# Local attention: the values become the weights of the probability product, the row sums are inverted for every lane, and the rotation is summed before its transposes

## The diff under test

Three things are changed in the attention.

1. `weigh`: the values (64 columns of a head) are the weights and the transposed probabilities (128 queries) are streamed, so that the output comes out transposed, two heads of a pair on the two halves of the columns. ScalarE copies it to SBUF (`copy_o`). The transposes of the output are gone.
2. The inverse of the row sums is now needed along the other axis: VectorE inverts the sums, each repeated over the 64 lanes of its head (128x512, `invert_sums`), TensorE transposes that (`spread_linv`), and `normalise_o` multiplies the copy with it.
3. The two products of a rotation are added on VectorE (queries) and POOL (keys), and one transpose per pair of heads replaces two that accumulate.

```diff
 # TensorE
 def transpose_rotated(l, i, bank, done):
     for hp in range(HP):
-        for a in range(2):
-            mm = pe.matmul(bank[:, hp * P:(hp + 1) * P], rot[:, i, a, hp * P:(hp + 1) * P],
-                           ident[:, :], start=(a == 0), stop=(a == 1), is_transpose=True)
+        mm = pe.transpose(bank[:, hp * P:(hp + 1) * P], rot[:, i, 0, hp * P:(hp + 1) * P], ident[:, :])
 def weigh(l, t, a):
-    pe.wait_ge(oTlo_ready, n)
+    pe.wait_ge(o_copied, n)
...
-    for i in range(4):
-        h = 4 * a + 2 * (i % 2) + i // 2
+    for j in range(2):
+        hp = 2 * a + j
         for b in range(2):
-            mm = pe.matmul(ps[7][:, h * HD:(h + 1) * HD], pT[:, a, i, b, :],
-                           values[:, value_slot(l, t - 1 + b), h * HD:(h + 1) * HD], start=(b == 0), stop=(b == 1))
+            for half in range(2):
+                h = 2 * hp + half
+                mm = pe.matmul(ps[7][half * HD:(half + 1) * HD, hp * P:(hp + 1) * P],
+                               values[:, value_slot(l, t - 1 + b), h * HD:(h + 1) * HD],
+                               pT[:, a, 2 * half + j, b, :], start=(b == 0), stop=(b == 1))
-def transpose_o(l, t):
-    pe.wait_ge(on_ready, q_before(l, t) + 1)
+def spread_linv(l, t):
+    pe.wait_ge(linv_ready, q_before(l, t) + 1)
     for hp in range(HP):
-        mm = pe.transpose(ps[7][:, hp * P:(hp + 1) * P], onorm[:, hp * P:(hp + 1) * P], ident[:, :])
+        mm = pe.transpose(linv_bank(t)[:, hp * P:(hp + 1) * P], linv[:, hp * P:(hp + 1) * P], ident[:, :])
 def step(l, t):
+    if t > 1:
+        pe.wait_ge(q_hi, q_before(l, t) + 1)
+        pe.wait_ge(q_lo, q_before(l, t) + 1)
+        spread_linv(l, t - 1)
     score(l, t, 0)
     score(l, t, 1)
     project_k(l, t + 1)
+    if t > 1:
+        pe.wait_ge(on_ready, q_before(l, t - 1) + 1)
     project_q(l, t + 1)
-    if t > 1:
-        transpose_o(l, t - 1)
...
 # last step of a layer, TensorE
+    spread_linv(l, t - 1)       # ahead of score(l, t, 0)
-    transpose_o(l, t - 1)
...
-    transpose_o(l, t)
+    pe.wait_ge(hid_ready, l * NG * NM + 1)
+    spread_linv(l, t)
 # VectorE
 def rotate(l, t, i, src, n, turned, done):
...
-    ins.then_inc(done, 1)
+    ins.then_inc(turned, 1)
+    dve.wait_ge(turned, n + 1)
+    dve.tensor_tensor(rot[:, i, 0, :], rot[:, i, 0, :], rot[:, i, 1, :], ALU.add).then_inc(done, 1)
+def invert_sums(l, t):
+    n = q_before(l, t)
+    dve.wait_ge(exped, 8 * n + 8)
+    dve.wait_ge(linv_spread, n)
+    dve.reciprocal(linv[:, :].rearrange("p (h d) -> p h d", h=H),
+                   lsum[:, t % 2, :].unsqueeze(2).to_broadcast((P, H, HD))).then_inc(linv_ready, 1)
 def normalise_o(l, t):
-    dve.wait_ge(exped, 8 * n + 8)
-    dve.reciprocal(linv[:, :], lsum[:, t % 2, :]).then_inc(linv_ready, 1)
-    dve.wait_ge(linv_ready, n + 1)
-    dve.wait_ge(pv_done, 2 * n + 2)
-    dve.tensor_tensor(onorm (128x512), ps[7], linv[:, :].unsqueeze(2).to_broadcast((P, H, HD)), ALU.mult)
+    dve.wait_ge(linv_spread, n + 1)
+    dve.wait_ge(o_copied, n + 1)
+    dve.tensor_tensor(onorm[:, :, :], oraw[:, :, :],
+                      linv_bank(t)[:, :].rearrange("p (h t) -> p h t", h=HP), ALU.mult).then_inc(on_ready, 1)
 def split_oT(l, t):        # reads onorm in SBUF instead of ps[7]
...
 def step(l, t):
...
     if t + 2 < T:
         split_hT(l, t + 2)
+    invert_sums(l, t)
     split_q(l, t + 1)
     split_k(l, t + 1)
 # last step of a layer, VectorE
-    normalise_o(l, t)
-    gate(l, 0, 0)
+    invert_sums(l, t)
+    gate(l, 0, 0)
+    normalise_o(l, t)
 # ScalarE: at the head of a step, ahead of the exponentials
+def copy_o(l, t):
+    act.wait_ge(pv_done, 2 * n + 2)
+    act.wait_ge(on_ready, n)
+    act.activation(oraw[:, :, :], ps[7][:, :].rearrange("p (h t) -> p h t", h=HP), ACT.Copy).then_inc(o_copied, 1)
 # POOL
 def rotate_keys(l, t):
...
-    ins.then_inc(k_prod, 1)
+    ins.then_inc(k_turned, 1)
+    pool.wait_ge(k_turned, n + 1)
+    pool.tensor_tensor(rot[:, 1, 0, :], rot[:, 1, 0, :], rot[:, 1, 1, :], ALU.add).then_inc(k_prod, 1)
```

More of the change, by code:

```diff
@@ L178, in program @@
         lsum = sb("lsum", [P, 2, H])
-        linv = sb("linv", [P, H])
-        onorm = sb("onorm", [P, INNER])
+        linv = sb("linv", [P, INNER], over="spare")
+        oraw = sb("oraw", [P, HP, P], over="spare", skip=INNER)
+        onorm = sb("onorm", [P, HP, P])
         oT = sb("oT", [P, 2, HP, P], F32R)
@@ L264, in program @@
         q_squared, q_summed, q_clipped, q_inverted = sems("q_squared q_summed q_clipped q_inverted")
-        q_prod, khat_ready, k_prod, qT_ps, kT_ps, q_hi, q_lo, k_hi, k_lo = sems(
-            "q_prod khat_ready k_prod qT_ps kT_ps q_hi q_lo k_hi k_lo")
+        q_turned, q_prod, khat_ready, k_turned, k_prod, qT_ps, kT_ps, q_hi, q_lo, k_hi, k_lo = sems(
+            "q_turned q_prod khat_ready k_turned k_prod qT_ps kT_ps q_hi q_lo k_hi k_lo")
         scored, maxed, bias_ready, exped, pT_ps, pTA_ready, pTB_ready, pv_done = sems(
             "scored maxed bias_ready exped pT_ps pTA_ready pTB_ready pv_done")
-        linv_ready, on_ready, oT_ps, oT_ready, oTlo_ready, wo_done, x_attn = sems(
-            "linv_ready on_ready oT_ps oT_ready oTlo_ready wo_done x_attn")
+        linv_ready, linv_spread, o_copied, on_ready, oT_ready, oTlo_ready, wo_done, x_attn = sems(
+            "linv_ready linv_spread o_copied on_ready oT_ready oTlo_ready wo_done x_attn")
         ffn_stats, ffn_moments, ffn_var, ffn_rstd, hn_ready, hnT_ps, hnT_ready, hnT_hi, hnT_lo0, hnT_lo1 = sems(
@@ L317, in v_bank, with linv_bank @@
             return ps[6] if t else ps[1]
+        def linv_bank(t):
+            return ps[4] if t + 1 < T else ps[5]
         def xT_bank(k, i):
@@ L694, in copy_pT @@
                 ins.then_inc((pTA_ready, pTB_ready)[a], 1)
+            def copy_o(l, t):
[3 more added lines that the diff above has]
+                act.activation(oraw[:, :, :], ps[7][:, :].rearrange("p (h t) -> p h t", h=HP), ACT.Copy).then_inc(o_copied, 1)
             def step(l, t):
+                if t > 1:
+                    copy_o(l, t - 1)
                 exps(l, t, 0)
@@ L751, in _ @@
                     step(l, t)
+                copy_o(l, T - 2)
                 copy_hnT(l, 0)
@@ L760, in _ @@
                 act.wait_ge(pv_done, 2 * q_before(l, T - 1) + 1)
-                for m in range(NM):
+                gelu(l, 0, 0)
+                copy_o(l, T - 1)
+                for m in range(1, NM):
                     gelu(l, 0, m)
@@ L952, in weigh @@
                 pe.wait_ge((pTA_ready, pTB_ready)[a], n + 1)
-                pe.wait_ge(oTlo_ready, n)
+                pe.wait_ge(o_copied, n)
                 if a == 0:
                     pe.wait_ge(v_ready, kv_before(l, t) + 1)
-                for i in range(4):
-                    h = 4 * a + 2 * (i % 2) + i // 2
+                for j in range(2):
+                    hp = 2 * a + j
                     for b in range(2):
-                        mm = pe.matmul(ps[7][:, h * HD:(h + 1) * HD], pT[:, a, i, b, :],
-                                       values[:, value_slot(l, t - 1 + b), h * HD:(h + 1) * HD], start=(b == 0), stop=(b == 1))
+                        for half in range(2):
[3 more added lines that the diff above has]
+                                           pT[:, a, 2 * half + j, b, :], start=(b == 0), stop=(b == 1))
                 mm.then_inc(pv_done, 1)
-            def transpose_o(l, t):
-                pe.wait_ge(on_ready, q_before(l, t) + 1)
+            def spread_linv(l, t):
+                pe.wait_ge(linv_ready, q_before(l, t) + 1)
                 for hp in range(HP):
-                    mm = pe.transpose(ps[7][:, hp * P:(hp + 1) * P], onorm[:, hp * P:(hp + 1) * P], ident[:, :])
-                mm.then_inc(oT_ps, 1)
+                    mm = pe.transpose(linv_bank(t)[:, hp * P:(hp + 1) * P],
+                                      linv[:, hp * P:(hp + 1) * P], ident[:, :])
+                mm.then_inc(linv_spread, 1)
             def project_out(l, t):
@@ L1271, in split_oT @@
                 n = q_before(l, t)
-                dve.wait_ge(oT_ps, n + 1)
-                dve.tensor_copy(oT[:, 0, :, :], ps[7][:, :].rearrange("p (h t) -> p h t", h=HP)).then_inc(oT_ready, 1)
+                dve.wait_ge(on_ready, n + 1)
+                dve.tensor_copy(oT[:, 0, :, :], onorm[:, :, :]).then_inc(oT_ready, 1)
                 dve.wait_ge(oT_ready, n + 1)
-                dve.tensor_tensor(oT[:, 1, :, :], ps[7][:, :].rearrange("p (h t) -> p h t", h=HP),
-                                  f32(oT[:, 0, :, :]), ALU.subtract).then_inc(oTlo_ready, 1)
+                dve.tensor_tensor(oT[:, 1, :, :], onorm[:, :, :], f32(oT[:, 0, :, :]), ALU.subtract).then_inc(oTlo_ready, 1)
             def sum_squares(l, n, half, squared, summed, clipped):
@@ L1292, in sum_q, with rotate @@
                 sum_squares(l, q_before(l, t), 1, q_squared, q_summed, q_clipped)
-            def rotate(l, t, i, src, done):
```

(22 more changed lines are left out.)

## The computation

```python
def rotary_xpos(q, k):
    ...
    q = q * cos * scale + rotate_half(q) * sin * scale
    k = k * cos / scale + rotate_half(k) * sin / scale
    return (q, k)
...
q = l2norm(q) * qs
k = l2norm(k) * ksc
q, k = rotary_xpos(q, k)
# local_attention: each window sees itself and the window before it
sim = jnp.einsum('bhwid,bhwjd->bhwij', bq, bk)
attn = jax.nn.softmax(jnp.where(mask, -big, sim), axis=-1)
out = jnp.einsum('bhwij,bhwjd->bhwid', attn, bv)
x = x + out.reshape(b, n, 512) @ wo          # 8 heads of 64
```

## The kernel as it stood

| | before |
|---|---|
| time, median of three runs | 342.48 us |
| the profiled execution: its own time | 340.17 us |
| the profiled execution: span of the slowest core | 338.4 us |
| PE busy (matmul) | 302.3 us, 89% |
| PEld busy (weight load) | 260.7 us, 77% |
| DVE busy (VectorE) | 206.2 us, 61% |
| ACT busy (ScalarE) | 151.0 us, 45% |
| POOL busy (GpSimd) | 163.5 us, 48% |
| chain that ended last, by engine | PE 65%, DVE 16%, ACT 7%, issue 4%, DMA 3%, POOL 3% |

### Its profile

The page is one execution under the profiler, slowest core; times in us unless marked ns, Lnnn a source line. Parts: engine busy times, 40 slices in busy tenths (PEclk is TensorE's granted clock), DMA queues, the critical chain, the costliest instruction groups (busy, mean ns, idle before and its releaser), DMA issues.

```text
span 338.4 us, 5386 instructions; the slowest of 8 cores (326.0 to 338.4 us)
## 1 busy us (share of the span) xinstructions
PE 302.3 (89%) x1944; PEld 260.7 (77%) x1944; DVE 206.2 (61%) x534; ACT 151.0 (45%) x349; POOL 163.5 (48%) x156
## 2 busy tenths in 40 slices
PE   0893795969999999999998999999999989997996
PEld 0662763756979798798997999788888878896995
DVE  2258877854546382868277745355848497667561
ACT  1468232434736282736433251282828283922120
POOL 2227802590766749252045248349494946023550
PEclk9996798776888888888886888889999999999899
DMA  6898300000000000023001000160000000000101
GB/s 159 213 344 285 99 1 0 1 3 0 1 2 8 2 0 10 1 54 143 10 11 59 2 0 0 55 195 2 1 10 0 10 0 11 0 10 8 33 1 47
DMA packets 9777, 15.11 MB, mean 45 GB/s; under 512 B 1470, under 2 KB 8267, under 8 KB 9752
## 3 DMA queue, kind: packets, MB, share of 16 engines
q1 hardware_dynamic: 9464, 14.62, 14.1%
q0 software_dynamic: 288, 0.16, 0.4%
HBM read 13.63 MB, written 0.66 MB: 42 GB/s over the span
## 4 chain that ended last, share of the span: by engine, by line
PE 65%; DVE 16%; ACT 7%; issue 4%; DMA 3%; POOL 3%; SPq 1%; POOLq 0%; ACTq 0%; DVEq 0%
PE ps L959 12%; PE ps L1025 11%; PE ps L891 10%; PE ps L908 6%; PE ps L974 5%; PE ps L1035 5%; PE ps L937 4%; ACT probs L683 4%; PE ps L947 3%; DMA xq<-x_seq 3%; PE ps L927 2%; DVE rowmax L1340 2%; PE ps L853 1%; PE ps L966 1%; PE ps L814 1%
## 5 line engine op out<-in xcount | busy, mean ns | idle before, releaser
L466 POOL TENSOR_TENSOR rn<-ssum,minus_half 128x8 f32<-128x8 f32 x21 | 35.0, 1668 | 42.4 <-DVE ssum L1285 42.2
L683 ACT ACTIVATE probs<-ps,negmax,rn 128x256 f32<-128x256 f32 x80 | 44.1, 567 | 22.8 <-DVE negmax L1344 22.5
L891 PE MATMUL ps<-attn_hi_sb,xT 128*128 128x512 f32 x128 | 49.6, 446 | 0.0
L535 POOL TENSOR_TENSOR hidl<-hid,hidh 114x256 fp32r<-114x256 f32 (+3 forms) x24 | 21.1, 878 | 54.3 <-DVE hidh L1432 54.3
L1340 DVE TENSOR_REDUCE rowmax<-ps 128x2 f32<-128x512 f32 x40 | 27.4, 684 | 27.4 <-PE ps L937 27.4
L959 PE MATMUL ps<-values,pT 128*128 128x64 f32 x320 | 41.7, 290 | 0.5 <-ACT pT L692 0.5
L959 PEld LDWEIGHTS ps<-values,pT 128*128 128x128 f32 x320 | 41.1, 209 | 1.0 <-ACT pT L692 1.0
L891 PEld LDWEIGHTS ps<-attn_hi_sb,xT 128*128 128x128 f32 x128 | 27.7, 217 | 6.5
L1025 PE MATMUL ps<-hnTh,w_hi 128*114 128x256 f32 (+3 forms) x96 | 31.9, 332 | 0.5 <-DVE hnTl L1419 0.5
L1025 PE MATMUL ps<-hnTh,w_lo 128*114 128x256 f32 (+3 forms) x96 | 30.9, 322 | 0.0
L1025 PE MATMUL ps<-hnTl,w_hi 128*114 128x256 f32 (+3 forms) x96 | 30.9, 321 | 0.0
(11 more groups left out here) (160 smaller groups left out, 706.6 us busy)
## 6 DMA issues: line engine op xcount, KB each, us to landing
attn_w<-wqkv SPq DMA_DIRECT2D x2, 1536.0 KB, 15.2
w_flat<-w SPq DMA_DIRECT2D x2, 1364.0 KB
w_in<-w SPq DMA_DIRECT2D x2, 570.0 KB
xq<-x_seq SPq DMA_DIRECT2D x2, 512.0 KB, 7.7
attn_w<-wo SPq DMA_DIRECT2D x2, 512.0 KB, 10.4
rows<-rows SPq DMA_DIRECT2D x1, 769.0 KB
xw<-xw SPq DMA_DIRECT2D x1, 768.0 KB, 9.5
state<-x_own SPq DMA_DIRECT2D x1, 768.0 KB, 17.4
```

The lines of the kernel that those rows point to most:

```text
L466: pool.tensor_tensor(rn[:, t % 2, c], ssum[:, c], minus_half[:, 0:H], ALU.pow).then_inc(inverted, 1)
L535: pool.tensor_tensor(hidl[0:MW[m], m, 0:width], hid[0:MW[m], m, 0:width], f32(hidh[0:MW[m], m, 0:width]), ALU.subtract).then_inc(hid_lo, 1)
L683: act.activation(probs[:, a, i, :], ps[2 * a + i // 2][:, (i % 2) * D:(i % 2 + 1) * D], ACT.Exp, scale=rn[:, t % 2, H + h:H + h + 1], bias ...
L891: mm = pe.matmul(bank[:, :], xT[:, a, c, at:at + P], wqkv_s[b][:, c, i * INNER:(i + 1) * INNER], start=(c == n == 0), stop=(c == DC - 1 an ...
```

## Measured

Slower: a run takes 4.0% more time than it did.

| | before | after |
|---|---|---|
| first measurement, median | 342.39 us | 357.11 us |
| ratio, first measurement | | 1.040, 95% interval 1.026 to 1.053 |
| second measurement, on another chip, median | 331.54 us | 355.17 us |
| ratio, second measurement | | 1.069, 95% interval 1.061 to 1.077 |
| the profiled execution: its own time, span of the slowest core | shown above | 354.88 us, 353.1 us |

The change makes the kernel slower. The medians are over all runs, and the ratios only over those that a lower granted clock did not set apart from the others of the same kernel; the second ratio compares like with like, since in the first measurement six cores of the kernel before were granted a clock of only 0.87 to 0.88 in the profiled execution (0.95 to 0.96 on the other two, whose spans were 329.3 and 326.0 us).

The account below looks back on a forecast made before the run. The prediction took TensorE as the limit before and VectorE, behind the wide reciprocal, after: eight steps cost 12 us, less 1.5 us for steps with a slower TensorE clock, giving 353 us, 8 in 10 between 339 and 360.

Parts of the forecast that it names:

- a cost per element: VectorE's reciprocal: 8.25 ns for each further element, so 4.35 us for 512 elements per partition.
- TensorE's spare time is spent waiting for VectorE: Before each next tile's scores: VectorE, behind its wide reciprocal, makes them start 1.5 us later than 251.14, in eight steps.
- the prediction's picture: VectorE, not TensorE, holds the next tile's scores in eight steps, four a layer, 12 us in all.
- a gain not collected: TensorE's key transposes wait for POOL's sum, about 1.4 us behind 245.80, so little of TensorE's saving is collected.
- about 1.1 us a half: Value product on TensorE: 64 instead of 128 weight columns on two column halves, from 1.73 to about 1.1 us.
- little of this would be collected: TensorE's savings, 0.87 us of transposes a step and the shorter value product, mostly lost as key transposes wait for POOL.
- The strongest way to a faster kernel: Wide reciprocal takes about 0.7 us, TensorE stays the limit and keeps about 0.5 us a step: 338 us; faster 0.17.

## Looking back

### Why the prediction was right in direction and size, and half right in cause

**The main cause.** The loss is two costs of about equal size. The change was 6.9% slower than the kernel before on the chip of the second measurement (355.17 against 331.54 us). On another chip it was still 2.9% slower than the kernel before with only the reciprocal made narrow (8 sums inverted, then copied to 512 lanes: 342.66 us) and 2.8% slower with only POOL's sum of the rotated keys taken away (TensorE's transposes add them, as before: 342.65 us), and with both edits the loss was gone (333.69 us, a ratio of 0.996). Both edits together are worth some 7 points, about 24 us; each alone takes away about 4. By the distances between the first row maxima of successive tiles, a measure of the length of a step, which grew by 18.4 us in all, the reciprocal is worth 7.9 to 8.8 us and the key sum 9.7 to 10.7.

**The reciprocal.** The prediction read a cost per element out of two narrow reciprocals (8 and 12 elements, 33 ns apart) and got 4.35 us for 512 elements. The trace after has 3.34 us: the slope from 8 to 512 elements is (3338 - 195) / 504 = 6.2 ns and not 8.25, a quarter less. The kind of cost was right; four elements apart was a short base for it. The Trainium skill ("VectorE: DVE Perf Modes", section "First, the fixed hardware budget") says that the reciprocal is an iterated division with a repeat count of 8. It gives no time. In the trace the reciprocal took 3.34 us and a 128x512 product 0.69 us, which fits a repeated operation.

**Who sets the step.** The step of the prediction that failed is "TensorE's spare time is spent waiting for VectorE": all eight steps, four in each layer, were to be held by VectorE behind its reciprocal. On the profiled core TensorE waited for it in four of them, 0.92, 0.92, 1.72 and 2.64 us. In all eight it had stood 1.2 us in front of the key transposes, until POOL's sum ended, and in the four steps without a wait for VectorE the work right behind POOL's sum ran at a lower granted clock. In the one that was read in full the clock was at 1.2 GHz for 3.35 us, and TensorE reached the scores 0.9 us after VectorE had the keys ready. With POOL's sum taken away and the wide reciprocal kept, TensorE waited for VectorE in all eight steps, 10.0 us in all on core 5: without the key sum the prediction's picture holds.

**POOL's sum.** The prediction saw that the key transposes would wait for the sum, sized it at about 1.4 us (measured 1.26), and booked it as a gain not collected, at no cost. It was a cost. The wait is not all of it: it left TensorE idle, and in four of the eight steps the work right behind it ran at a lower clock, in the step that was read at half speed. With the narrow reciprocal a step so slowed was about 2.5 us longer than with the sum taken away, and a step with only the wait 0.3 to 1.0 us. With the narrow reciprocal, putting the second half of the value product into that wait brought the first three steps of both layers from 107.9 to 98.9 us in all, with POOL's sum unchanged (99.6 with the sum taken away instead); the whole kernel went from 2.9% to 0.9% over the kernel before. The trace before could have shown where this sum would fall (POOL's products of the keys end at 245.80 us, and TensorE transposes them next), but none of the rows that the prediction read shows the price of an idle TensorE at that place.

**What was right.** The value product was forecast at about 1.1 us a half and took 1.09 at full clock (1.09 is read from the timeline, which has 1.90 before; the chain of waits has 1.73 before). The Trainium skill ("TensorEngine Tiling (Array Packing)", section "Key Properties") says that different tiles of the array can load weights and multiply in parallel. The 16 products took 1.09 us with 128 streamed columns each, where 16 with 64 columns and twice the weight columns had taken 1.90 on the timeline, which fits it; whether the halves overlapped was not measured by itself. That little of this would be collected held too: even without the two costs the kernel only matched the one before.

**The other side.** The strongest way to a faster kernel was a cheap reciprocal, ending at 338 us. The reciprocal was made cheap, and the kernel was still 2.9% slower: that way missed the key sum.

**The number.** 353 us was forecast between 339 and 360, and 357.11 measured. That it came this near is partly chance. The forecast added 10.5 us, all of it for the reciprocal, to a kernel before whose cores had mostly been granted less clock. Where they had not, the change costs 23.6 us: in the distances between tiles the reciprocal came to 7.9 to 8.8 us, and POOL's sum of the keys, which the forecast had at nothing, to 9.7 to 10.7.

### What to carry to other kernels

When a sum is taken off a busy engine and given to a slower one, ask what stands behind it in the busy engine's list: an engine in order waits at that place, and TensorE may come out of the wait at half its clock. Put independent work between the request and the use; here one line moved up took away most of that cost (2.9% over the kernel before became 0.9%). And invert before spreading: the reciprocal of 8 sums and a copy took 0.62 us where the reciprocal of the spread sums took 3.34.

### What the runs showed of the hardware

A multiplication of 128x8 on VectorE took 0.17 us by itself and 1.19 to 1.21 us when it began 0.1 us after POOL's 128x512 addition in SBUF; it ended with the addition, within 0.1 us. With the addition removed it was back at 0.17 us:

```profile
L1318 DVE TENSOR_SCALAR ssum<-ssum 128x8 f32<-128x8 f32 x8 | 1.4, 173 | 0.3
```

That group is of the kernel with the keys summed by the transposes, layer 2, busy us and mean ns; in the same layer the changed kernel has it at 683 ns on average, since four of the eight meet the addition:

```profile
L1315 DVE TENSOR_SCALAR ssum<-ssum 128x8 f32<-128x8 f32 x8 | 5.5, 683 | 0.3
```

The Trainium skill ("SBUF — State Buffer", section "Who interferes with whom") says that VectorE and GpSimd share one pair of ports, which one instruction holds to its end while the other waits. The trace agrees for this pair of instructions. POOL is slowed as well: its two half-width products of the keys took 1.42 us before and 1.93 in the changed kernel, where VectorE's addition of the queries (0.69 us) ran beside them; with that addition and POOL's sum taken away they took 1.40 to 1.44.

Behind the wait for POOL's sum TensorE's granted clock fell in some steps and not in others. In the second step of layer 2 TensorE had been busy for 0.66 of 1.85 us, and the clock was at the lower level (0.50, 1.2 GHz) for the next 3.35 us; in the third it had been busy for 0.70 of 1.90 us, and the clock was 1.00 for the next 4.20 us. No run shows what decides. With the keys summed by the transposes, and TensorE at work there, it was 1.00 over the steps of both layers on core 5.
